# Gate weight rounded inside the self projections, up weight beside attention 1, both without GpSimd

## The diff under test

The gate weight is loaded at the start of the self projections and rounded there, in rows of 512 columns placed between the other work of VectorE; ScalarE makes the grid. The up weight is rounded beside attention 1; its first five rows are loaded during the projections. GpSimd does none of the rounding. The inverse is negated, and the bound, the addition and the subtraction are two operations of VectorE (maximum and add, then maximum and subtract, where the subtraction turns the sign back). Some tensors move: w1o is loaded in the projections and no longer at the start, wg takes the place of w0o and w1o, and h and wgT change places.

```diff
-            for n in ("w0o", "w1o"):
-                sp.dma_start(s.w[n][:], s.dram[n]).then_inc(s.loaded[n], 16)
+            sp.dma_start(s.w["w0o"][:], s.dram["w0o"]).then_inc(s.loaded["w0o"], 16)
...
-                other(2)
             if beside:
-                beside.finish(dve)
+                beside.finish(dve, ch)
...
-                if beside and t >= 1:
-                    beside.scalar(act, 2)
...
-            if beside:
-                beside.pool(pool)
...
+GATE_GROUPS = ((0, 4), (4, 8), (8, IC))
+GATE_ROWS = 4
+WU_AHEAD = 5
+class GateRounding:
+    GRIDS = 4
+    def __init__(self, nc, sem, s):
+        self.nc, self.s, self.wg = nc, s, s.w["wg"]
+        self.grids = Region(nc, s.xn_at).tensor("gate_grid", [P, self.GRIDS, D])
+        self.loaded = [sem(f"gate_loaded{g}") for g in range(len(GATE_GROUPS))]
+        self.divided, self.sized, self.added, self.rounded = (
+            sem("gate_" + n) for n in ("divided", "sized", "added", "rounded"))
+    def scale_of(self, r):
+        return self.s.gate_scale[:, r].unsqueeze(2).broadcast_to([P, D // BLOCK, BLOCK])
+    def load(self, sp):
+        for g, (a, b) in enumerate(GATE_GROUPS):
+            sp.dma_start(self.wg[:, a:b], self.s.dram["wg"][:, a:b]).then_inc(self.loaded[g], 16)
+    def scales_of(self, dve, ch, g):
+        v, (a, b) = self.nc.vector, GATE_GROUPS[g]
+        dve.wait_ge(self.loaded[g], 16)
+        for r in range(a, b):
+            ch.add(v.tensor_reduce(self.s.gate_scale[:, r], blocks(self.wg[:, r]), AX.X, ALU.max, apply_absolute_value=True))
+        ch.sync()
+        sc, inv = self.s.gate_scale[:, a:b], self.s.gate_inverse[:, 0:b - a]
+        ch.link(v.tensor_scalar(sc, sc, float(np.float32(1 / 6)), 1e-12, ALU.mult, ALU.max))
+        ch.link(v.reciprocal(inv, sc))
+        ch.link(v.tensor_scalar(inv, inv, -(1.0 - 2.0 ** -23), None, ALU.mult))
+    def divide(self, dve, *rows):
+        for r in rows:
+            a = next(a for a, b in GATE_GROUPS if a <= r < b)
+            inv = self.s.gate_inverse[:, r - a].unsqueeze(2).broadcast_to([P, D // BLOCK, BLOCK])
+            self.nc.vector.tensor_tensor(blocks(self.wg[:, r]), blocks(self.wg[:, r]), inv, ALU.mult).then_inc(self.divided, 1)
+    def size(self, act, r):
+        act.wait_ge(self.divided, r + 1)
+        if r >= self.GRIDS:
+            act.wait_ge(self.rounded, r - self.GRIDS + 1)
+        self.nc.scalar.activation(self.grids[:, r % self.GRIDS], self.wg[:, r], ACT.Abs, scale=WeightRounding.GRID).then_inc(self.sized, 1)
+    def add(self, dve, *rows):
+        for r in rows:
+            q, grid = self.wg[:, r], self.grids[:, r % self.GRIDS]
+            dve.wait_ge(self.sized, r + 1)
+            self.nc.vector.scalar_tensor_tensor(q, grid, WeightRounding.GRID, q, ALU.max, ALU.add).then_inc(self.added, 1)
+    def subtract(self, dve, *rows):
+        for r in rows:
+            q, grid = self.wg[:, r], self.grids[:, r % self.GRIDS]
+            dve.wait_ge(self.added, r + 1)
+            self.nc.vector.scalar_tensor_tensor(q, grid, WeightRounding.GRID, q, ALU.max, ALU.subtract).then_inc(self.rounded, 1)
+    def join(self, dve, *rows):
+        for r in rows:
+            dve.wait_ge(self.rounded, r + 1)
+            self.nc.vector.tensor_tensor(blocks(self.wg[:, r]), blocks(self.wg[:, r]), self.scale_of(r), ALU.mult)
...
+        gate = GateRounding(nc, sem, s)
         block = ctx.enter_context(nc.Block())
+        @block.sync
+        def _(sp):
+            gate.load(sp)
+            sp.wait_ge(S["k_ps"], HP)
+            sp.dma_start(s.w["w1o"][:], s.dram["w1o"]).then_inc(s.loaded["w1o"], 16)
+            sp.wait_ge(S["q_ps"], HP)
+            sp.dma_start(s.w["wu"][:, 0:WU_AHEAD], s.dram["wu"][:, 0:WU_AHEAD]).then_inc(s.loaded["wu"], 16)
...
-            pe.wait_ge(S["v_lo"], HP)
             for n in range(2 * NT):
                 t, half = n // 2, slice(n % 2 * D, (n % 2 + 1) * D)
+                pe.wait_ge(S["v_lo"], HP // 2 if n == 0 else HP)
...
+            for r in range(GATE_ROWS):
+                gate.size(act, r)
...
+                if 3 <= g <= 6:
+                    gate.size(act, 1 + g)
+            for r in range(8, IC):
+                gate.size(act, r)
...
-            for g in range(2):
-                rest("k", g)
+            def key_out(g):
+                dve.wait_ge(S["k_ps"], g + 1)
+                v.tensor_copy(s.KT[:, g, :], bank(4 + g % 2)).then_inc(S["k_out"], 1)
+            def value_out(n):
+                dve.wait_ge(S["v_ps"], n + 1)
+                v.tensor_copy(s.V[:, n // 2, n % 2 * D:(n % 2 + 1) * D], bank(n % 4)).then_inc(S["v_out"], 1)
+            rest("k", 0), rest("k", 1)
             for t in range(NT):
                 dve.wait_ge(S["xt_hi"], t + 1)
                 v.tensor_tensor(xt_lo[:, :, group(t)], s.XT[:, :, group(t)], xt_hi[:, :, group(t)].bitcast(F32),
                                 ALU.subtract).then_inc(S["xt_lo"], 1)
-            for g in range(HP):
-                if g + 2 < HP:
-                    rest("k", g + 2)
-                dve.wait_ge(S["k_ps"], g + 1)
-                v.tensor_copy(s.KT[:, g, :], bank(4 + g % 2)).then_inc(S["k_out"], 1)
-                rest("q", g)
-            for g in range(HP):
-                rest("v", g)
-            for n in range(2 * NT):
-                dve.wait_ge(S["v_ps"], n + 1)
-                v.tensor_copy(s.V[:, n // 2, n % 2 * D:(n % 2 + 1) * D], bank(n % 4)).then_inc(S["v_out"], 1)
+            rest("k", 2), rest("k", 3), gate.scales_of(dve, ch, 0), gate.divide(dve, 0, 1)
+            key_out(0), rest("k", 4), gate.divide(dve, 2, 3)
+            key_out(1), rest("k", 5), gate.add(dve, 0, 1)
+            key_out(2), rest("k", 6), gate.subtract(dve, 0, 1)
+            key_out(3), rest("k", 7), gate.join(dve, 0, 1)
+            key_out(4), gate.add(dve, 2, 3), gate.subtract(dve, 2)
+            key_out(5), gate.subtract(dve, 3), gate.join(dve, 2, 3)
+            key_out(6), rest("q", 0), rest("q", 1), rest("q", 2)
+            key_out(7), rest("q", 3), rest("q", 4)
+            rest("v", 0), gate.scales_of(dve, ch, 1)
+            rest("v", 1), rest("q", 5), rest("q", 6)
+            rest("v", 2), rest("q", 7), gate.divide(dve, 4, 5)
+            rest("v", 3), gate.divide(dve, 6, 7)
+            rest("v", 4), gate.add(dve, 4)
+            rest("v", 5), gate.add(dve, 5), gate.subtract(dve, 4, 5)
+            rest("v", 6), gate.join(dve, 4, 5), gate.add(dve, 6)
+            rest("v", 7), gate.add(dve, 7), gate.subtract(dve, 6)
+            value_out(0), gate.subtract(dve, 7), gate.join(dve, 6, 7)
+            value_out(1), gate.scales_of(dve, ch, 2)
+            value_out(2), gate.divide(dve, 8, 9, 10)
+            value_out(3), gate.add(dve, 8, 9, 10)
+            value_out(4), gate.subtract(dve, 8, 9, 10)
+            value_out(5), gate.join(dve, 8, 9, 10)
+            value_out(6), value_out(7)
...
-    CHUNKS = 2 * IC * D // WIDTH
-    BY_POOL = CHUNKS // 2
+    CHUNKS = IC * D // WIDTH
...
-            if n % (self.CHUNKS // 2) == 0:
-                dve.wait_ge(self.s.loaded["wg" if n == 0 else "wu"], 16)
-            if n >= 2 * len(self.scale):
-                for k in range(2):
-                    self.wait_joined(dve, n + k - 2 * len(self.scale))
+            if n == 0:
+                dve.wait_ge(self.s.loaded["wu"], 16)
+            if n == 2:
+                assert 2 * self.WIDTH <= WU_AHEAD * D
+                dve.wait_ge(self.s.loaded["wu_rest"], 16)
             for k in range(2):
...
-            ch.link(v.tensor_scalar(inv, inv, 1.0 - 2.0 ** -23, None, ALU.mult))
-            self.floor(dve, n)
-            self.join_by_vector(dve, n - 2)
+            ch.link(v.tensor_scalar(inv, inv, -(1.0 - 2.0 ** -23), None, ALU.mult))
             for k in range(2):
-                if n + k >= self.STAGES:
-                    self.wait_joined(dve, n + k - self.STAGES)
...
-    def floor(self, dve, end):
-        for n in range(self.floored, end):
-            grid = self.grid[n % self.STAGES][:]
-            dve.wait_ge(self.sized, n + 1)
-            self.nc.vector.tensor_scalar(grid, grid, self.GRID, None, ALU.max).then_inc(self.ready, 1)
-        self.floored = max(self.floored, end)
...
+            if n >= 2:
+                self.complete(dve, ch, n - 2)
+    def complete(self, dve, ch, n):
+        v, pair = self.nc.vector, (n, n + 1)
+        q, grid = (lambda k: self.q[k % self.STAGES][:]), (lambda k: self.grid[k % self.STAGES][:])
+        for k in pair:
+            dve.wait_ge(self.sized, k + 1)
+            ch.add(v.scalar_tensor_tensor(q(k), grid(k), self.GRID, q(k), ALU.max, ALU.add))
+        ch.sync()
+        for k in pair:
+            ch.add(v.scalar_tensor_tensor(q(k), grid(k), self.GRID, q(k), ALU.max, ALU.subtract))
+        ch.sync()
+        for k in pair:
+            ch.add(self.join(v, k))
+        ch.sync()
+    def finish(self, dve, ch):
+        self.complete(dve, ch, self.CHUNKS - 2)
...
```

(65 more changed lines are left out.)

## The program it belongs to

```python
def _L0_attn_ref(x, Wq, Wk, Wv, Wo, bo):      # 16 heads of 64
    q = (x @ Wq).reshape(b, s, H, DH)
    k = (x @ Wk).reshape(b, s, H, DH)
    v = (x @ Wv).reshape(b, s, H, DH)
    scores = jnp.einsum('bqhd,bkhd->bhqk', q, k) * SCALE
    attn = jax.nn.softmax(scores, axis=-1)
    out = jnp.einsum('bhqk,bkhd->bqhd', attn, v).reshape(b, s, H * DH)
    return out @ Wo + bo

def fp4_quant_dequant(x):
    xb = x.reshape(shape[:-1] + (shape[-1] // 16, 16))
    scale = jnp.maximum(jnp.max(jnp.abs(xb), axis=-1, keepdims=True) / 6.0, 1e-12)
    xn = xb / scale
    idx = jnp.searchsorted(_MID, jnp.abs(xn))  # _GRID: 0, 0.5, 1, 1.5, 2, 3, 4, 6
    return (_GRID[idx] * jnp.sign(xn) * scale).reshape(shape)

def fp4_linear(x, w):
    return jnp.einsum('bsk,nk->bsn', fp4_quant_dequant(x), fp4_quant_dequant(w))
gate = fp4_linear(x, w_gate)                   # 512 -> 1408
y = fp4_linear(x, w_up)
x = fp4_linear(jax.nn.silu(gate) * y, w_down)

x = x + _L0_xattn_ref(_layernorm(x), ctx_1024, ...)
x = x + _L0_attn_ref(_layernorm(x), L0_attn_Wq, L0_attn_Wk, L0_attn_Wv, L0_attn_Wo, L0_attn_bo)
x = x + _L0_ffn_ref(_layernorm(x), L0_ffn_w_gate, L0_ffn_w_up, L0_ffn_w_down)
# a second level of cross attention, time mix, channel mix and a small layer follows
```

## Where the time went without the edit

| | us |
|---|---|
| median of three runs | 1604.23 (1603.49 to 1605.72) |
| profiled execution, own time | 1608.64 |
| its span | 1606.8 |
| TensorE busy in the span | 1445.7 (90%) |
| VectorE busy | 723.1 (45%) |
| ScalarE busy | 496.0 (31%) |
| GpSimd busy | 510.1 (32%) |

### Its profile

The page is one execution under the profiler, slowest core; times in us unless marked ns, Lnnn a source line. Parts: engine busy times, 40 slices in busy tenths (PEclk is TensorE's granted clock), DMA queues, the critical chain, the costliest instruction groups (busy, mean ns, idle before and its releaser), DMA issues. The chain is left out here.

```text
span 1606.8 us, 26572 instructions
## 1 busy us (share of the span) xinstructions
PE 1445.7 (90%) x11152; PEld 1060.3 (66%) x11152; DVE 723.1 (45%) x1265; ACT 496.0 (31%) x824; POOL 510.1 (32%) x292
## 2 busy tenths in 40 slices
PE   7787986648997989999999999999999999798995
PEld 3565874333443677888888888888888876334873
DVE  2354259989624633232332323323233232675832
ACT  0313312131201214324243242432424335342612
POOL 6102028766412333133131331313313121224921
PEclk9768977768998999999999999999999999899997
DMA  6200030010101321101111111110101104203000
GB/s 245 117 41 1 1 144 1 0 72 0 79 0 39 120 92 53 53 33 60 31 53 53 32 60 32 53 53 32 60 31 53 48 37 153 105 1 125 0 1 26
DMA packets 49140, 88.01 MB, mean 55 GB/s; under 512 B 28536, under 2 KB 41088, under 8 KB 45952
## 3 DMA queue, kind: packets, MB, share of 16 engines
q1 hardware_dynamic: 49024, 86.32, 15.1%
HBM read 76.61 MB, written 9.70 MB: 54 GB/s over the span
## 5 line engine op out<-in xcount | busy, mean ns | idle before, releaser
L1181 POOL TENSOR_TENSOR ctx_hi<-ctx_raw,one 128x1536 fp32r<-128x1536 f32 (+1 forms) x32 | 91.5, 2858 | 564.8 <-DMA ctx_raw<-in_ctx 396.0
L1379 ACT COPY ET<-PS 128x512 f32<-128x512 f32 (+1 forms) x224 | 129.5, 585 | 277.1 <-PE PS L1283 202.2
L1482 DVE TENSOR_SCALAR_CACHE_REDUCE E<-PS 128x384 f32<-128x384 f32 (+1 forms) x256 | 131.8, 571 | 180.5 <-PE PS L1260 180.0
L1451 DVE TENSOR_TENSOR V<-PS,vbias 128x512 f32<-128x512 f32 (+1 forms) x104 | 71.7, 690 | 192.6 <-PE PS L1227 192.5
L1227 PE MATMUL PS<-ctx_raw_r,wk_hi 128*128 128x384 f32 (+1 forms) x512 | 128.2, 355 | 0.0
L1227 PE MATMUL PS<-wv_lo,ctx_hi 128*128 128x512 f32 (+1 forms) x416 | 127.6, 406 | 0.0
L1386 ACT ACTIVATE E<-E,peak 128x1601 f32<-128x1601 f32 x64 | 103.5, 1622 | 66.8 <-DVE peak L1487 66.8
L1283 PE MATMUL PS<-ident,E 128*128 128x128 f32 (+1 forms) x832 | 123.1, 273 | 0.5 <-issue 0.5
L1227 PE MATMUL PS<-ctx_hi,wk_hi 128*128 128x384 f32 (+1 forms) x512 | 120.6, 357 | 1.4 <-POOL ctx_raw_r L1184 1.4
L1227 PE MATMUL PS<-wv_hi,ctx_hi 128*128 128x512 f32 (+1 forms) x416 | 120.4, 411 | 0.8 <-issue 0.8
L1184 POOL TENSOR_TENSOR ctx_raw_r<-ctx_raw,ctx_hi 128x1536 fp32r<-128x1536 f32 (+1 forms) x32 | 116.9, 3653 | 2.5
(11 more groups left out here) (290 smaller groups left out, 2373.6 us busy)
## 6 DMA issues: line engine op xcount, KB each, us to landing
ctx_raw<-in_ctx SPq DMA_DIRECT2D x24, 768.0 KB, 4.3
ctx_raw<-in_ctx_first SPq DMA_DIRECT2D x8, 900.0 KB, 4.5
rel_scr<-rel_out SPq DMA_DIRECT2D x8, 640.0 KB, 3.7
fwk<-in_fwk SPq DMA_DIRECT2D x1, 4096.0 KB, 12.3
fwv<-in_fwv SPq DMA_DIRECT2D x1, 4096.0 KB, 13.7
corr<-rel_scr SPq DMA_DIRECT2D x64, 48.0 KB
p_scr<-E SPq DMA_DIRECT2D x16, 192.0 KB, 2.3
near<-p_scr SPq DMA_DIRECT2D x64, 48.0 KB
```

The lines of the kernel that those rows point to most:

```text
L1181: nc.gpsimd.tensor_tensor(ctx_hi[r][:, :, 0:n], ctx_raw[r][:, :, 0:n], one[:].unsqueeze(1).broadcast_to([P, KC, n]), ALU.mult).then_inc(S[ ...
L1379: nc.scalar.copy(ET[0:n, j % ET_RING, :], src[0:n, :]).then_inc(S["et_out"], 1)
L1451: v.tensor_tensor(V[0:rows, at % V_RING, :], bank(4 + NUMBER[unit] % 2)[0:rows, :], vbias[0:rows, :], ALU.add).then_inc(S["v_out"], 1)
L1482: v.tensor_scalar(E[:, p, k0:k0 + n], bank(r)[:, 0:n], 1.0, None, ALU.mult, ALU.max, accum_out=tops[:, p, c:c + 1]).then_inc(S["s_out"], 1)
```

## On the chip

The edit saved 2.7% of the run time.

The changed kernel takes 1560.03 us (median of four runs, 1559.45 to 1561.45); the kernel before took 1604.24 us beside it. The ratio is 0.9725, with a 95% interval of 0.9708 to 0.9741: 44 us faster.

The account below looks back on a forecast made before the run. Between 212 and 341 us VectorE was taken to bound the kernel. From 1604 us, about 45 us gained in attention 1 and 2 us lost to late evictions gave 1561 us, range 1554 to 1573.

Parts of the forecast that it names:

- the cost in the projections: Projections, 141 to 212 us: eleven gate rows add some 40 us of VectorE work, which just fits; may cost 2 us.
- the waits in attention 1: Attention 1, VectorE: some 10 us go to waits for the first scores and softmaxes.
- The main cause: Attention 1: VectorE bounds it; moving the gate half out and removing GpSimd ends it at 296 instead of 341 us.
- VectorE's operations were long because GpSimd worked beside them: Weight rounding beside attention 1: a pair of divisions takes 1.69 us with GpSimd idle, 4.64 us once it rounds.
- The price of a pair: Up-weight rounding in attention 1: about 9.6 us of VectorE per pair of weight chunks, 38 us for four pairs.
- The end of attention 1: VectorE done near 291 us, TensorE about as late; stage ends at 296 us instead of 341, a gain of about 45.
- attention's own work: Attention 1: VectorE's work for attention itself, apart from the weight rounding, about 27 us.
- TensorE's chain for the last tile: End of attention 1: transposes, values, two copies, projection and norm start near 273 us, ending about when VectorE does.
- late evictions: Projections: with VectorE at about 65 of 71 us, these may cost 2 us.
- The clock of the feed-forward stage: Feed-forward stage: starting after less idle time, its clock may hold better, worth perhaps 1 us.
- The way to the other side: Projections: eleven gate rows each stall TensorE 4 us, low clock keeps attention 1 as long; about 1645 us; slower: chance 0.02.

## Looking back

### Why the prediction was right

Forecast were 1561 us, 1554 to 1573, with a chance of 0.97 for faster; measured were 1560.03. The mechanism and the total were right. Of the terms, the cost in the projections was wrong and the waits in attention 1 were too small, and part of the total's closeness is luck, as told below.

- **The main cause.** Attention 1 was bound by VectorE, busy 115.2 of 128.8 us, and it shrank to 85.1 us. The change shortened VectorE's chain there in two ways. With the gate half moved away but GpSimd still rounding the up weight, the kernel took 1573.5 us, 33 less than before. With nothing moved and VectorE doing all the rounding alone, it took 1594.4 us, 12 less. (These runs stood beside a kernel before of 1606.4 us.) The two sum to 45 us, and the change, which does both, brought 44: they add, and the move is the larger. They can add because removing GpSimd with nothing moved brought nothing up to the first operation on the up weight (61.1 us with and without it); the 12 us came behind it, in the up half, which the change leaves where it was.
- **VectorE's operations were long because GpSimd worked beside them.** This was read from the trace of the kernel before, where a pair of divisions took 1.69 us at 230.64 us and 4.64 us at 236.21. GpSimd's first operation of the rounding stands between them:

```profile
235.79 2.03 POOL L710 TENSOR_TENSOR fp4w_q<-fp4w_q,fp4w_grid 128x704 f32<-128x704 f32 x1 [18.50 <-DVE fp4w_grid L677]
```

  It held: with GpSimd's part simply left out and VectorE's list unchanged, VectorE was busy 77.1 us instead of 115.2 and the kernel took 1570.6 us, 36 less. Most of that is spent when VectorE takes the additions, subtractions and eight joins over: with those done by VectorE in the same place, its busy time was 103.7 us. So GpSimd took some 27 us off VectorE there (103.7 - 77.1) and cost it 38 (115.2 - 77.1). The 27 are that few because VectorE alone has the bound folded into its additions and subtractions; as operations of their own the bounds took 8.1 us with GpSimd's part left out. Without the folding it would be about 35 against 38, an estimate from these numbers that no run tested.
- **The price of a pair** was put at 9.6 us and measured 9.7. The combined operations (maximum and add, maximum and subtract) took 1.69 us a pair, the same as a plain two-source operation, as assumed.
- **The end of attention 1.** Forecast was a stage of 84 us, from 212 to 296, and it took 85.1. This fits better than its terms: 38 us of pairs, 27 of attention's own work on VectorE and 10 of waits make 75 us, which from 212 gives 287 and not the 291 that was written, and a few us for waits stood on top. So 9 of the 84 us had no row behind them. Measured were 38 and 28 us of work, 16 of waits (3.80, 1.12, 2.85, 5.42 and 2.13 us, and 1.00 for the last norm) and 3 between instructions and stages. TensorE's chain for the last tile began 68 us into the stage instead of 61. The waits, put at 10 us, were the term that was too small, and that the unexplained 9 us covered it is luck. The longest wait in the changed kernel, VectorE's and what TensorE did before it:

```profile
228.28 7.09 PE L304 MATMUL PS<-KT,BQ 128*128 128x64 f32 x32
235.48 1.22 DVE L369 TENSOR_REDUCE a_mx<-PS 128x16 f32<-128x1024 f32 x1 [5.42 <-PE PS L304]
```

  These scores took 7.09 us at a granted clock of 0.50, and the first ones of the stage 3.76. They took 7.09 us in the kernel before as well, but there VectorE was still at work on the gate weight and did not wait. With VectorE's chain shorter, TensorE's slow stretches show.
- **The cost in the projections was the step that failed.** Two us were allowed for late evictions, and none came. VectorE's added work was 36.3 us against about 40 forecast, and the stage took 69.9 us against 70.9. TensorE's products followed one another without idle time from 137.47 to 206 us. With the gate rounding left out altogether the kernel took 1558.6 us, the same within the interval, and the projections took 69.2 us. About half of the 0.9 us gained there arose in the first sixteen products, 6.11 us at a granted clock of 0.59 against 6.57 at 0.54; the cause of the rest stays open.
- **The clock of the feed-forward stage** was thought to hold better after less idle time, for perhaps 1 us, and that was left out of the sum of 1561. The first 47.46 us of the stage are as long in both traces (341.25 to 388.71 before, 292.52 to 339.98 after). The whole stage took 175.7 us before and 172.4 after, at a higher granted clock: 0.70 before and 1.00 after in the ten microseconds that begin 70 us into it. But that did not go by the idle time: with 17.7 us of idle time ahead (the move with GpSimd kept on the up weight) it took 172.4 us too, and with 4.8 us (gate rounding left out), 9.4 (GpSimd's part left out) and 14.1 (VectorE alone, nothing moved) 174.4 us each. And all that follows the stage was 2.7 us longer after the change. So this gain is not shown to be an effect of the change.
- **The way to the other side** was that the gate work starves TensorE in the projections, each of eleven rows stalling it by 4 us, for about 1645 us (the sum, 1604 and 44, is 1648). It did not come near: the gate rows stand behind what TensorE waits for, and every key and value copy came in time for its bank.

The Trainium skill, SBUF — State Buffer, section "Who interferes with whom", says that a VectorE instruction with two SBUF inputs contends with a GpSimd instruction that reads SBUF, while one with at most one SBUF input, outside its two-port modes, does not. The traces agree. Beside GpSimd, the division (both sources in SBUF) went from 1.69 to 4.64 us a pair; the reduction, with one source, stayed at 1.67, and the residual, one of whose two sources is in PSUM, took 0.68 us where it takes 0.69 with GpSimd idle.

### What to carry to other kernels

Before a second engine is counted as free help, compare the same operation of the first engine in a stretch where the helper is idle and in one where it works. Here it was 1.69 against 4.64 us: without the helper's work this kernel was 36 us shorter, and still 12 us shorter when VectorE took that work over. What counts is how many such operations the first engine has left while the helper works: in the half where the helper did the joins too, the stage was as long with it as without. Work of a busy engine in one stage went for nothing into an earlier stage in which that engine was 35% busy, with each piece placed behind the copy that the bottleneck engine needs next. When a stage has shrunk until two engines arrive within a microsecond of each other, as here, a further cut on one of them alone can be expected to bring little; that was not tried.

### What was not expected of the hardware

Two of attention's own weighings of the scores (1024 elements, both sources in SBUF) also paid for GpSimd, and so did some of the small one-source steps. The kernel before, VectorE's timeline:

```profile
242.30 2.50 DVE L381 TENSOR_TENSOR XT<-XN,a_sm 128x1024 f32<-128x1024 f32 x1
...
255.48 0.68 DVE L356 TENSOR_TENSOR X<-PS,X 128x512 f32<-128x512 f32 x1
...
257.02 1.67 DVE L657 TENSOR_REDUCE fp4w_scale<-wg 128x44 f32<-128x704 f32 x2
258.72 1.53 DVE L660 TENSOR_SCALAR fp4w_scale<-fp4w_scale 128x88 f32<-128x88 f32 x1
260.28 0.70 DVE L661 RECIPROCAL fp4w_inverse<-fp4w_scale 128x88 f32<-128x88 f32 x1
...
295.10 1.22 DVE L381 TENSOR_TENSOR XT<-XN,a_sm 128x1024 f32<-128x1024 f32 x1
```

These took 2.50 us where a weighing takes 1.22 with GpSimd idle, and a scaling of 88 elements 1.53 us where it takes 0.20, although it has one tensor source. The Trainium skill, SBUF — State Buffer, "Who interferes with whom", counts tensor_scalar among the operations that can take both port pairs and then contend, which this row bears out: the scaling lasted until 260.25, and GpSimd's subtraction beside it ran from 258.51 to 260.18. The reduction and the reciprocal, right beside it, kept their lengths.

The last weighing, at 295.10, kept its 1.22 us although GpSimd worked. There it was GpSimd's subtraction, begun after it, that was longer than the one above:

```profile
258.51 1.67 POOL L712 TENSOR_TENSOR fp4w_q<-fp4w_q,fp4w_grid 128x704 f32<-128x704 f32 x1
...
295.26 2.61 POOL L712 TENSOR_TENSOR fp4w_q<-fp4w_q,fp4w_grid 128x704 f32<-128x704 f32 x1
```

The profiled execution of the kernel before had lost 3.3 us already in the 38 us before the projections, at a low clock of TensorE: a projection of attention 0 took 4.99 and 5.40 us, at granted clocks of about 0.7, where the profiled execution after took 3.65 and 3.70.
